# Order of queries, t, normalise, blocks and output in a differential attention kernel, with moved tiles

**Trace summary.** One profiled execution on the slowest core, in us unless ns is written; L12 is line 12 of the kernel. 1 busy time (PEld: TensorE's weight loads), 2 busy tenths in 40 slices (PEclk: granted clock), 3 DMA queues, 4 the chain that ended last, 5 costly groups with the idle time before them and its releaser, 6 DMA issues.

```text
span 241.9 us, 5538 instructions
## 1 busy us (share of the span) xinstructions
PE 236.5 (98%) x2003; PEld 234.5 (97%) x2003; DVE 165.6 (68%) x418; ACT 153.5 (63%) x400; POOL 120.5 (50%) x101
## 2 busy tenths in 40 slices
PE   7999999999999999999999999999999999999994
PEld 7999999999999999999999999999999999999993
DVE  2367778766766777667667776676677766668683
ACT  4545566677766666776666667766666676666773
POOL 2374166454456664544566545446665453662240
PEclk9999999999999999999999999999999999999999
DMA  6910345455454544555354555545445456442304
GB/s 211 351 54 0 108 116 174 142 163 175 147 156 113 163 144 160 170 175 156 113 149 143 165 164 160 173 125 160 147 139 163 143 173 173 129 136 93 116 13 173
DMA packets 32714, 35.26 MB, mean 146 GB/s; under 512 B 4016, under 2 KB 19632, under 8 KB 32688
## 3 DMA queue, kind: packets, MB, share of 16 engines
q1 hardware_dynamic: 32256, 34.75, 46.5%
q10 hardware_dynamic: 432, 0.17, 0.3%
HBM read 18.65 MB, written 16.25 MB: 144 GB/s over the span
## 4 chain that ended last, share of the span: by engine, by line
ACT 50%; DVE 26%; PE 11%; issue 7%; DMA 4%; SPq 1%; POOL 1%; DVEq 0%
ACT a_cut L560 13%; DVE x_l L640 10%; ACT x_h L530 8%; ACT e_nat L550 8%; ACT t_h L536 8%; DVE neg_max L666 7%; ACT a_h L545 6%; ACT v_h L541 5%; PE o_ps L289 4%; DVE neg_top L673 3%; DVE exp_bias L675 3%; DVE r_den L679 2%; DMA a_keys<-a_dram 2%; PE t_ps L289 2%; DMA we_in<-in_we_rows 1%
## 5 line engine op out<-in xcount | busy, mean ns | idle before, releaser
L252 POOL TENSOR_TENSOR a_l<-a_keys,a_h 128x512 fp32r<-128x512 f32 x30 | 38.8, 1292 | 94.4 <-ACT a_h L545 94.3
L550 ACT ACTIVATE e_nat<-s_ps,exp_bias 128x256 f32<-128x256 f32 x64 | 29.8, 471 | 64.6 <-DVE exp_bias L675 64.6
L262 POOL TENSOR_TENSOR x_h<-x_col,zeros 128x512 fp32r<-128x512 f32 x31 | 40.0, 1289 | 12.2 <-DMA x_col<-in_x_columns 7.6
L661 DVE STREAM_TRANSPOSE a_blocks<-a_cut 128x512 f32<-128x512 f32 x30 | 21.3, 711 | 33.8 <-ACT a_cut L560 33.7
L264 POOL TENSOR_TENSOR x_l<-x_col,x_h 128x512 fp32r<-128x512 f32 x31 | 40.3, 1301 | 2.4
L560 ACT ACTIVATE a_cut<-e_nat,neg_alpha_p,r_den 128x256 f32<-128x256 f32 x60 | 32.9, 595 | 6.8 <-DVE r_den L679 6.8
L640 DVE SCALAR_TENSOR_TENSOR x_l<-o_ps,rT,x_h 128x256 fp32r<-128x256 f32 x64 | 28.0, 479 | 7.9 <-ACT x_h L530 7.9
L647 DVE SCALAR_TENSOR_TENSOR t_l<-t_ps,h0T,t_h 128x256 fp32r<-128x256 f32 x64 | 28.0, 479 | 2.0 <-ACT t_h L536 1.6
L530 ACT ACTIVATE x_h<-o_ps,rT 128x256 fp32r<-128x256 f32 x64 | 27.2, 482 | 1.9 <-PE o_ps L289 1.4
L536 ACT ACTIVATE t_h<-t_ps,h0T 128x256 fp32r<-128x256 f32 x64 | 26.2, 459 | 1.4 <-PE t_ps L289 1.4
L289 PE MATMUL v_ps<-wv_h,x_h 128*128 128x258 f32 x128 | 26.0, 285 | 0.0
(11 more groups left out here) (113 smaller groups left out, 518.1 us busy)
## 6 DMA issues: line engine op xcount, KB each, us to landing
x_col<-in_x_columns SPq DMA_DIRECT2D x32, 256.0 KB, 3.2
out<-o_sb SPq DMA_DIRECT2D x31, 256.0 KB, 3.3
a_dram<-a_blocks SPq DMA_DIRECT2D x30, 256.0 KB, 2.2
a_keys<-a_dram SPq DMA_DIRECT2D x120, 64.0 KB, 2.0
wv_in<-in_wv_rows SPq DMA_DIRECT2D x2, 256.0 KB, 5.8
wk2T_in<-in_wk_columns SPq DMA_DIRECT2D x1, 257.0 KB, 5.2
we_in<-in_we_rows SPq DMA_DIRECT2D x1, 256.0 KB, 3.2
wp_in<-in_wp_rows SPq DMA_DIRECT2D x1, 256.0 KB, 4.0
```

The costliest lines, as they stand in the source:

```text
L252: nc.gpsimd.tensor_tensor(a_l[:, i % 2].rearrange("p k (s b j) -> p (k s) b j", s=ST, b=QB), keys_of(i), a_h[:, i % 2].bitcast(F32).rearra ...
L262: nc.gpsimd.tensor_tensor(x_h[:, j % 2], x_col[:, j % NX], zeros[:], ALU.add).then_inc(xh_done, 1)
L550: last = activation(e_nat[:, s, :], s_ps[:, s, :], ACT.Exp, bias=exp_bias[:, s:s + 1], accum_out=den[:, s:s + 1])
```

**Old kernel.**

| | before |
|---|---|
| time, median of 2 runs | 248.25 us (245.18 to 251.33) |
| the profiled execution | 243.72 us |
| its span, first to last instruction | 241.9 us |
| TensorE busy | 236.5 us, 98% of the span |
| VectorE busy | 165.6 us, 68% |
| ScalarE busy | 153.5 us, 63% |
| GpSimd busy | 120.5 us, 50% |
| granted TensorE clock, mean | 1.000 of full speed |
| one period, from one transpose of blocks (119.85) to the next (126.77) | 6.92 us |
| chain of work that ended last | ACT 50%, DVE 26%, PE 11%, issue 7%, DMA 4% |

**Task.**

```python
# x: (32, 256, 256), cond: (32, 256)
u = gelu(cond @ W_proj + b_proj)
x = x + (u @ W_u)[:, None, :] + x @ W_e                 # x1
Q1 = cond @ Wq1 + bq1;  K1 = cond @ Wk1 + bk1           # the same row at each position
Q2 = x @ Wq2 + bq2;     K2 = x @ Wk2 + bk2
V = concat([cond, x]) @ Wv + bv
A = softmax(Q2 @ K2.T / 16) - alpha * softmax(Q1 @ K1.T / 16)
x = x + A @ V
```

**Modification.** On TensorE, `queries(i + 1)` stands ahead of `mix(i - 2)` in each period. On ScalarE, `t_high(i + 1)` stands ahead of `normalise(i)`, and on VectorE `t_low(i + 1)` ahead of `blocks(i)`, in every period and not the first alone. On VectorE, `output(i - 2)` moves from ahead of `denominator(i)` to behind `blocks(i)`. The product for u moves from the middle of the first `rows_of_x1` to behind it, one idle matmul more is run at the start, and a gap of 160 bytes per partition between the tiles of t and v is taken out, which moves v and all tiles behind it. The waits on semaphores and the number of buffers stay as they were.

```diff
-        gap_behind_t = sb("gap_behind_t", [P, 40])
...
-        IDLE = 15
+        IDLE = 16
...
                 if i == 0:
-                    pe.wait_ge(ld["cond"], 16)
-                    pe.wait_ge(ld["wp"], 16)
-                    vector_product(u_ps, wp_in, condT).then_inc(prep_pe["u"], 1)
                     pe.wait_ge(prep_sb["wl"], 1)
...
             rows_of_x1(0)
+            pe.wait_ge(ld["cond"], 16)
+            pe.wait_ge(ld["wp"], 16)
+            vector_product(u_ps, wp_in, condT).then_inc(prep_pe["u"], 1)
             pe.wait_ge(ld["wq1"], 16)
...
+                queries(i + 1)
                 if i >= 2:
                     mix(i - 2)
-                queries(i + 1)
                 if i == 0:
                     rows_of_x1(2)
...
                 exponent(i)
+                t_high(i + 1)
                 if i == 0:
-                    t_high(1)
                     act.wait_ge(prep_sb["p1_columns"], 1)
                 normalise(i)
-                if i >= 1:
-                    t_high(i + 1)
                 v_high(i + 1)
...
+                denominator(i)
+                t_low(i + 1)
+                blocks(i)
                 if i >= 2:
                     output(i - 2)
-                denominator(i)
-                if i == 0:
-                    t_low(1)
-                blocks(i)
-                if i >= 1:
-                    t_low(i + 1)
                 v_low(i + 1)
```

**Estimate beforehand.** The x1 rows' wait for the late output was taken as the bound: 7.31 us through the output, hand-over 0.22 and x1 rows 1.53 make 9.06 us a period; 28 x 2.1 = 59 us of loss, forecast 306 us, range 298 to 313.

**Effect.** Run time went up by 20.7%.

| | before | after |
|---|---|---|
| time, median | 244.26 us (10 runs) | 294.65 us (11 runs) |
| ratio to before | | 1.2071, 95% interval 1.2043 to 1.2099 |
| span of the profiled execution | 241.9 us | 292.5 us |
| one period, mid-trace | 6.92 us | 8.73 to 8.78 us |

The change makes the kernel 21% slower, by 50.4 us.

What follows compares the result with a forecast made beforehand.

Steps and rivals of the forecast that it cites:

- The loop is 9.06 us, perhaps 9.0 with overlaps: From x1 rows to x1 rows through the late output: 2.1 us more than 6.92, in 28 periods, 59 us.
- to the end of the blocks: From x1's start on ScalarE: 6.05 us before, t ahead of normalise adds 0.81, and 0.23 of waiting is saved.
- hand-over to TensorE: Hand-over to TensorE in the loop: at most 0.22 us, read from the end of t to the scores.
- x1 rows up to x1 on ScalarE: On TensorE, the x1 rows take 1.53 us to their modelled end.
- The smaller edits: Start-up edits are worth tenths of a us; whatever A v gains from moved tiles hides inside the longer loop.
- the shorter loop on ScalarE: On ScalarE, t fills the 0.23 us wait for the reciprocal, but TensorE alone already needs about 6.9 us.
- The strongest way to no loss: If the output's wait did not end last, the shorter ScalarE loop would leave TensorE's own pace, about 246 us.

**Why the prediction was right in the cause and too high in the size.**

The main cause of the 50.4 us is the place of the output. The x1 rows of batch i+2 accumulate in the PSUM bank of batch i-2, so TensorE may start them only when VectorE has read that bank. The output that reads it was moved from ahead of the denominator to behind the blocks of batch i, and those hang on exponent and normalise of batch i, which hang on the x1 of batch i+1, as VectorE takes x1's low part ahead of the maximum that the exponent needs. That closes a loop, x1 rows to x1 on ScalarE and VectorE, maximum, exponent, t, normalise, blocks, output and x1 rows again, which no engine can shorten by working ahead. It takes 8.74 us where a period took 6.92, and the wait stands in 28 periods: 28 x 1.82 = 51 us. With the output alone put back, the changed kernel took 253.35 us instead of 294.65; with the output alone moved, the kernel before took 282.75 instead of about 244.

**The direction and the mechanism** were as forecast: slower with a chance of 0.94, through the x1 rows' wait for the output of their bank, 28 times, and not through work or clock.

**The range failed.** 306 us was forecast with 298 to 313; measured are 294.65. The step that was mis-sized is the length of the loop, "The loop is 9.06 us, perhaps 9.0 with overlaps": it is 8.77 us in the turn read, 8.74 in most others, so 28 turns cost 51 us and not 59. The terms of the turn, which begins with x1 on ScalarE:

| term | forecast | measured in the kernel after |
|---|---|---|
| to the end of the blocks | 6.05 + 0.81 - 0.23 = 6.63 | 125.84 - 119.42 = 6.42 |
| output | 0.68 | 126.42 - 125.84 = 0.58 |
| hand-over to TensorE | 0.22 | 126.47 - 126.42 = 0.05 |
| x1 rows up to x1 on ScalarE | 1.53 | 128.19 - 126.47 = 1.72 |
| sum | 9.06 | 8.77 |

The durations were summed nearly as if each operation began when the one before had ended, with 0.06 us left for overlaps. They overlap by more: t begins 0.11 us before the exponent's last read is over (123.29 against 123.40 by their rows), normalise 0.13 before t's end, and the output 0.07 before the blocks' end. So putting t into the loop added 0.37 and not 0.58 us. The hand-over was too dear: 0.22 was taken from a gap in the kernel before, between the end of t on ScalarE and the scores, in which TensorE wasn't waiting for t at all; it was still busy with x1 rows. Where a wait really ends last, it is 0.05 us. The x1 rows were too cheap by 0.19: 0.13 of it is TensorE's restart from a standstill (0.58 against 0.45 us for the first four matmuls), and 0.03 the step from their modelled end to x1 on ScalarE, which the forecast left out. The net is 0.3 us a period, about 8 of the 11 us by which the forecast was too high.

**The base.** The other 3 us of the miss are the start. Of the 306 us, 59 were the loss, which leaves 247 us for the kernel before; more runs put it at 244.26. The two runs at hand had a median of 248.25 us (245.18 and 251.33), and the profiled execution took 243.72, which turned out nearer. With that base alone put right the sum would have been 303 us, with the loop alone 298, with both 295.

**The queries.** The forecast said that the queries ahead of A v would stall TensorE by some tenths in each period, hidden by the longer loop. With the output put back they cost 10.6 us (253.35 against 242.78 with the queries put back too), 0.31 us a period. But the way that ended last there was not the one meant, a wait for x1's low part alone: A v is done later, the output waits for it, and VectorE in its order holds the denominator and with it normalise back. TensorE's wait for x1's low part is the end of that chain. In the kernel as changed the queries did hide, as forecast: its turn is 0.37 us longer than with the output alone moved (8.74 against 8.37), and t in ScalarE's order accounts for all of it (6.42 against 6.05 us from x1 to the end of the blocks).

**The smaller edits.** That moved tiles and the start would be worth little was right: with output and queries in their old places and all else changed the kernel took 0.9969 of the time before (0.9941 to 0.9998). So the shorter loop on ScalarE gained next to nothing, as forecast. Which of the edits holds that fraction wasn't told apart.

**The strongest way to no loss**, a slack for the output that was misread, didn't occur: TensorE stood waiting for the output in 28 periods, 1.19 us in the turn read.

**What to carry to other kernels.**

When an instruction is moved on an engine with slack, look for who waits on its semaphore, and follow that chain until it comes back to the moved instruction. In a software pipeline with few buffers the read that frees a buffer is as urgent as the work that fills the next one; here an instruction of 0.65 us was worth 41 us by its place. A forecast of such a loop is summed by start-to-start times from the timeline and not by durations, and a hand-over is priced only at a row whose idle time names it.

**What the runs showed of the hardware.**

A hand-over from VectorE to a TensorE that stands waiting took 0.04 to 0.05 us (126.42 to 126.47 in the kernel after; 127.09 to 127.13 in the one with only the output put back).

TensorE restarts slowly: the first four matmuls behind the wait took 0.58 us until the next four began (126.47 to 127.05), against 0.45 behind no wait (126.32 to 126.77 in the kernel before, where the low part's four follow at once):

```profile
126.32 0.61 PE L289 MATMUL o_ps<-x_h,w_h 128*128 128x256 f32 x4
...
126.77 0.62 PE L289 MATMUL o_ps<-x_l,w_h 128*128 128x256 f32 x4
```

These rows of the kernel after show the weight loads at the restart and in the stream:

```profile
126.47 0.54 PEld L289 LDWEIGHTS o_ps<-x_h,w_h 128*128 128x128 f32 x4 [1.39 <-DVE o_sb L683]
126.94 0.54 PEld L289 LDWEIGHTS o_ps<-x_l,w_h 128*128 128x128 f32 x4
127.41 0.54 PEld L289 LDWEIGHTS o_ps<-x_h,w_l 128*128 128x128 f32 x4
```

In the stream a load begins 0.11 us before its matmul (127.41 against 127.52); at the restart both rows begin at 126.47, so the first load isn't hidden, which would account for most of the 0.13 us. The Trainium skill, TensorE: Matmul & The Clock Gate, Architectural detail, says that TensorE's queue can pull weight loads ahead of matmuls that are in flight; the stream's 0.11 us agrees, and at the restart the matmuls ahead had ended, by their modelled ends, 1.19 us before.

The granted clock stayed at 2.4 GHz although TensorE stood for up to 1.4 us in each of 28 periods, 35.1 us in all.

TensorE's busy time rose from 236.5 to 251.0 us with one matmul more. Some 14.5 us of busy time are thus no work: with the 35.1 us of waiting they make 49.6 of the 50.6 us by which the span grew. Stalls hide in busy time, and the fall of its share from 98 to 86% tells less than was lost.
